# Two half chunks of the last dense expert moved behind eight expert tiles, on one core

## The edit

All eight tiles now come ahead of chunks 11 and 12, in steps of two: two tiles' up products, then the down products of the two before. Chunk 11's up product stands between the down products of tiles 5 and 6, both chunks' down products at the end. The tiles' down results rotate over three banks instead of two, chunk 12's up results have banks of their own, and the waits follow the banks. The first four blocks are stored once the last tile is added, the next two once chunk 11 is added.

```diff
@@ -55,7 +55,7 @@
 
 
     BY_POOL = DENSE
-    ADDITIONS = [("chunk", 10), ("tile", 0), ("tile", 1), ("chunk", 11)] + [("tile", t) for t in range(2, ALWAYS)] + [("chunk", 12)] \
+    ADDITIONS = [("chunk", 10)] + [("tile", t) for t in range(ALWAYS)] + [("chunk", 11), ("chunk", 12)] \
         + [("tile", t) for t in range(ALWAYS, RARE)]
     added_before, so_far = {}, 0
     for unit in ADDITIONS:
@@ -301,14 +301,15 @@
             return dense_w[:, dense_of(k), 2 * P:3 * P]
 
         def up_bank(k):
-            return 2 + 4 * (k % 2) if k < FIRST_PAIR else 2
+            return 2 + 4 * (k % 2) if k < FIRST_PAIR else (2, 6)[k - FIRST_PAIR]
+
 
 
         def tile_up_bank(t):
-            return bank[6 + t % 2][:, 0:2 * P]
+            return bank[(6, 7, 2, 3, 6, 7, 6, 7)[t] if t < ALWAYS else (6, 7)[t % 2]][:, 0:2 * P]
 
         def tile_down_bank(t):
-            return bank[t % 2][:, 0:D]
+            return bank[(0, 1, 5)[t % 3] if t < ALWAYS else t % 2][:, 0:D]
 
         def down_bank(k, b):
             if k < FIRST_DENSE:
@@ -355,8 +356,9 @@
             count = sp.value_load(tile_list[2:3, RARE:RARE + 1], min_val=0, max_val=RARE)
             more_groups(0)
 
-            sp.wait_ge(added, added_before[("chunk", CHUNKS - 1)])
+            sp.wait_ge(added, added_before[("chunk", FIRST_PAIR)])
             sp.dma_start(o_dram[:, halves(0), :], acc_blocks[:, halves(0), :]).then_inc(stored, 16)
+            sp.wait_ge(added, added_before[("chunk", FIRST_PAIR + 1)])
             sp.dma_start(o_dram[:, twos(2), :], acc_blocks[:, twos(2), :]).then_inc(stored, 16)
             sp.wait_ge(added, ADDED_ALWAYS)
             sp.dma_start(o_dram[:, twos(3), :], acc_blocks[:, twos(3), :]).then_inc(stored, 16)
@@ -531,11 +533,9 @@
             gate_dense(8)
             share(10)
             gate_dense(9)
-            rare_silu(0)
-            rare_silu(1)
+            for t in range(ALWAYS):
+                rare_silu(t)
             share(11)
-            for t in range(2, ALWAYS):
-                rare_silu(t)
             share(12)
 
             act.wait_ge(list_ready, 1)
@@ -770,18 +770,14 @@
             rare_hid(1)
             dve.wait_ge(dense_gates_ready, 1)
             add_dense(10)
+            for t in range(2, ALWAYS):
+                rare_hid(t)
+                add_rare(t - 2, to[t - 2])
             share(11)
-            add_rare(0, to[0])
-            add_rare(1, to[1])
-            rare_hid(2)
-            rare_hid(3)
+            add_rare(ALWAYS - 2, to[ALWAYS - 2])
+            add_rare(ALWAYS - 1, to[ALWAYS - 1])
+            share(12)
             add_dense(11)
-            add_rare(2, to[2])
-            for t in range(4, ALWAYS):
-                rare_hid(t)
-                add_rare(t - 1, to[t - 1])
-            share(12)
-            add_rare(ALWAYS - 1, to[ALWAYS - 1])
             add_dense(12)
 
             def more_groups(g):
@@ -916,8 +912,11 @@
 
 
             def share_up(k):
-                if k >= 2:
-                    pe.wait_ge(hid_ready, k if k > FIRST_PAIR - 1 else k - 1)
+
+                if k >= FIRST_PAIR:
+                    pe.wait_ge(r_hid_ready, (4, ALWAYS)[k - FIRST_PAIR])
+                elif k >= 2:
+                    pe.wait_ge(hid_ready, k - 1)
                 h = half_of(k)
                 pe.wait_ge(x2nT_ready[h], 2 - h)
                 if k >= FIRST_DENSE:
@@ -933,11 +932,12 @@
                     pe.wait_ge(list_ready, 1)
                     pe.wait_ge(tile_gates_ready, 1)
 
-                if k >= FIRST_DENSE + DENSE:
-                    if k < CHUNKS - 1:
-                        pe.wait_ge(gated_ready, HALF * (k - FIRST_DENSE - 1))
-                    else:
-                        pe.wait_ge(added, HALF)
+                if k == 10:
+                    pe.wait_ge(gated_ready, HALF)
+                elif k == 11:
+                    pe.wait_ge(added, added_before[("tile", 5)] + 1)
+                elif k == 12:
+                    pe.wait_ge(added, added_before[("chunk", 10)] + HALF)
                 first = k >= FIRST_DENSE or k % HJ == 0
                 final = k >= FIRST_DENSE or k % HJ == HJ - 1
                 for b in blocks_of(k):
@@ -995,8 +995,10 @@
             def rare_up(t, off):
                 pe.wait_ge(tile_w_loaded[t % W_RING], 16 * (t // W_RING + 1))
 
-                if t < 2:
-                    pe.wait_ge(hid_ready, FIRST_DENSE + DENSE)
+                if t < 4:
+                    pe.wait_ge(hid_ready, FIRST_DENSE + DENSE + t // 2)
+                elif t < 6:
+                    pe.wait_ge(r_hid_ready, t - 3)
                 else:
                     pe.wait_ge(r_hid_ready, t - 1)
                 xt = x2nT[:, bass.ds(off, S)]
@@ -1006,10 +1008,17 @@
 
             def rare_down(t):
                 pe.wait_ge(r_hid_ready, t + 1)
-                if t >= 2:
+
+                if t < 2:
+                    pe.wait_ge(acc_ready, 2)
+                elif t == 2:
+                    pe.wait_ge(gated_ready, 2 * HALF)
+                elif t < ALWAYS:
+                    pe.wait_ge(added, added_before[("tile", t - 3)] + 1)
+                elif t == ALWAYS:
+                    pe.wait_ge(added, ADDED_ALWAYS)
+                else:
                     pe.wait_ge(added, added_before[("tile", t - 2)] + 1)
-                else:
-                    pe.wait_ge(acc_ready, 2)
                 nc.tensor.matmul(tile_down_bank(t), tile_hid[:, t % 3, :], tile_w[:, t % W_RING, 2 * P:3 * P], start=True, stop=True)\
                     .then_inc(r_down_done, 1)
 
@@ -1024,18 +1033,16 @@
             rare_up(0, off[0])
             rare_up(1, off[1])
             share_down(10)
+            for t in range(2, ALWAYS, 2):
+                rare_up(t, off[t])
+                rare_up(t + 1, off[t + 1])
+                rare_down(t - 2)
+                rare_down(t - 1)
             share_up(11)
-            rare_down(0)
-            rare_down(1)
-            rare_up(2, off[2])
-            rare_up(3, off[3])
+            rare_down(ALWAYS - 2)
+            rare_down(ALWAYS - 1)
+            share_up(12)
             share_down(11)
-            rare_down(2)
-            for t in range(4, ALWAYS):
-                rare_up(t, off[t])
-                rare_down(t - 1)
-            share_up(12)
-            rare_down(ALWAYS - 1)
             share_down(12)
 
             def more_groups(g):
```

## The computation

```python
def swiglu(x, w1, w2, w3):
    return silu(x @ w1) * (x @ w2) @ w3

x = x + tanh(g_xattn) * attention(ctx, ctx, layernorm(x))
h = layernorm(x)
scores = sigmoid(h @ router_w)
top_idx = top_k(scores + expert_bias, 2)
gates = sum(one_hot(top_idx, 16) * scores[top_idx])
y = swiglu(h, shared_w1, shared_w2, shared_w3)
for e in range(16):
    y += swiglu(h, routed_w1[e], routed_w2[e], routed_w3[e]) * gates[:, e]
out = x + tanh(g_ffn) * y
```

## The kernel as it stood

| | |
|---|---|
| median of 3 runs | 74.22 us (73.93 to 74.92) |
| the profiled execution's own time | 73.88 us |
| its span, first to last instruction | 72.2 us |
| mean granted clock of TensorE | 0.985 |
| busy: PE, DVE, ACT, POOL | 60.9, 38.8, 26.0, 11.7 us |

### One profiled run, no edit

The page is one execution under the profiler, slowest core; times in us unless marked ns, Lnnn a source line. Parts: engine busy times, 40 slices in busy tenths (PEclk is TensorE's granted clock), DMA queues, the critical chain, the costliest instruction groups (busy, mean ns, idle before and its releaser), DMA issues.

```text
span 72.2 us, 1153 instructions
## 1 busy us (share of the span) xinstructions
PE 60.9 (84%) x341; PEld 42.9 (60%) x342; DVE 38.8 (54%) x159; ACT 26.0 (36%) x71; POOL 11.7 (16%) x26
## 2 busy tenths in 40 slices
PE   1997998596979995999999999999999999996200
PEld 0335877574744564576984577475676998884100
DVE  2074824688332259833569795864730398765300
ACT  0334858043738930044411323031156823332000
POOL 4005099804100000140000000000005260000000
PEclk9999999999999999999999999999999999999985
DMA  0898470000000000000000000610698300000560
GB/s 0 229 321 203 119 313 24 0 0 0 0 0 9 0 0 5 0 0 0 0 0 0 0 0 5 189 37 0 198 283 250 145 5 0 0 0 5 148 157 13
DMA packets 5084, 4.80 MB, mean 66 GB/s; under 512 B 336, under 2 KB 4816, under 8 KB 5072
## 3 DMA queue, kind: packets, MB, share of 16 engines
q1 hardware_dynamic: 3984, 3.93, 17.8%
q10 hardware_dynamic: 1088, 0.74, 3.6%
HBM read 4.15 MB, written 0.52 MB: 65 GB/s over the span
## 4 chain that ended last, share of the span: by engine, by line
PE 72%; DVE 9%; DMA 4%; issue 3%; ACT 3%; POOL 1%; DVEq 0%; POOLq 0%
PE bank L944 15%; PE bank L927 15%; PE bank L928 14%; DMA x_sb<-in_x_dram 4%; PE bank L831 3%; PE bank L827 3%; PE bank L1013 3%; PE bank L822 2%; PE bank L965 2%; PE bank L836 2%; PE bank L848 2%; PE bank L1005 2%; PE bank L1004 2%; DVE hid L648 2%; PE bank L807 1%
## 5 line engine op out<-in xcount | busy, mean ns | idle before, releaser
L648 DVE TENSOR_TENSOR hid<-silu_t,bank 128x512 f32<-128x512 f32 (+1 forms) x13 | 8.4, 645 | 9.8 <-ACT silu_t L484 8.5
L484 ACT ACTIVATE silu_t<-bank 128x512 f32<-128x512 f32 (+1 forms) x13 | 7.3, 563 | 15.3 <-PE bank L928 15.3
L944 PEld LDWEIGHTS bank<-shared_sb,hid 128*128 128x128 f32 x64 | 8.1, 191 | 3.7 <-issue 1.9
L944 PE MATMUL bank<-shared_sb,hid 128*128 128x128 f32 x64 | 8.7, 280 | 0.9 <-DVE hid L648 0.9
L927 PE MATMUL bank<-x2nT,shared_sb 128*128 128x512 f32 x16 | 8.3, 603 | 0.6 <-ACT x2nT L475 0.6
L928 PE MATMUL bank<-x2nT,shared_sb 128*128 128x512 f32 x16 | 8.2, 592 | 0.0
L376 POOL TENSOR_TENSOR rstd<-var_eps,neg_half 128x4 f32<-128x4 f32 x4 | 4.1, 1018 | 21.3 <-DVE var_eps L557 21.3
L807 PE MATMUL bank<-warm_rows 128*128 128x512 bf16 x14 | 5.3, 530 | 1.6 <-DVE warm_rows L578 1.5
L410 POOL TENSOR_TENSOR acc<-acc,gated 128x512 f32<-128x512 f32 x2 | 2.5, 1270 | 24.9 <-ACT gated L494 24.9
L928 PEld LDWEIGHTS bank<-x2nT,shared_sb 128*128 128x128 f32 x16 | 3.0, 190 | 3.8 <-issue 3.8
L944 PEld LDWEIGHTS bank<-dense_w,hid 128*128 128x128 f32 x32 | 4.1, 191 | 1.9 <-issue 1.0
(11 more groups left out here) (135 smaller groups left out, 103.1 us busy)
## 6 DMA issues: line engine op xcount, KB each, us to landing
tile_w<-in_routed_w_dram SPq DMA_DIRECT2D x8, 192.0 KB, 3.6
shared_sb<-in_shared_w_dram SPq DMA_DIRECT2D x1, 768.0 KB, 4.5
dense_w<-in_routed_w_dram SPq DMA_DIRECT2D x2, 192.0 KB, 2.5
params<-in_attn_params_dram ACTq DMA_DIRECT2D x1, 265.0 KB, 4.1
ctx_sb<-in_ctx_dram SPq DMA_DIRECT2D x1, 256.0 KB, 4.0
x_sb<-in_x_dram SPq DMA_DIRECT2D x1, 256.0 KB, 5.6
ctx_sb<-in_ctx_dram ACTq DMA_DIRECT2D x1, 256.0 KB, 5.8
out_dram<-acc SPq DMA_DIRECT2D x1, 256.0 KB, 2.6
```

The lines of the kernel that those rows point to most:

```text
L484: nc.scalar.activation(silu_t[:, k % 2, columns(k)], bank[up_bank(k)][:, columns(k)], ACT.Silu).then_inc(silu_ready, 1)
L648: nc.vector.tensor_tensor(hid[:, k % HID_RING, columns(k)], silu_t[:, k % 2, columns(k)], bank[up_bank(k) + 1][:, columns(k)], ALU.mult)\
L944: last = nc.tensor.matmul(down_bank(k, b)[:, b * P:(b + 1) * P], hid[:, k % HID_RING, b * P:(b + 1) * P], down_weights(k), start=first and ...
```

## Forecast, written ahead of the run

The prediction took TensorE as the path at the kernel's end. Gains of 0.54 and 0.45 us less 0.2 us left 0.8 us, plus 0.3 us for stores: 1.1 us off 74.22, so 73.1 us, range 72.3 to 73.9.

## Timing with the edit

The edit saved 1.5% of the run time.

The changed kernel took 73.18 us (median of 13 runs) beside 74.01 us of the kernel before (13 runs), 0.83 us less. The ratio is 0.9853, with a 95% interval of 0.9824 to 0.9882, which is 1.09 us less. In a second session the ratio was 0.9887 (0.9850 to 0.9925), 0.84 us less.

The account below looks back on a forecast made before the run.

Parts of the forecast that it names:

- The waits in the tile loop: TensorE, old tile loop: down products waiting for VectorE lose 0.27 us twice; steps of two remove 0.54 us.
- new wait at tile 6: Tile 6's up product needs the bank that tile 4's product on VectorE frees; estimated cost 0.2 us.
- Chunk 11's down product in the last wait: Half a chunk's down product moves into TensorE's wait before chunk 12's down product and is hidden: about 0.45 us.
- The sum of the two: Tile-loop and chunk 11 gains, less new waits, make the last addition 0.8 us earlier.
- The stores: End of kernel: first two stores issued earlier and further apart, so the last lands sooner; 0.3 us of a 1.2 us difference.
- VectorE falling behind: Three steps of two each wait 0.5 us for VectorE, giving 74.7 us; slower by over 2% had chance 0.04.

## Afterwards

### Why the prediction was right, and which of its terms were off

The prediction was 73.1 us, 1.1 us less than 74.22, made of 0.8 us for the last addition and 0.3 us for the stores. Measured were a median of 73.18 us and, by the ratios of two sessions, 1.09 and 0.84 us less. The main cause: TensorE stood still for less time between the tiles and ahead of the last chunk, so that the last addition ended 0.67 us earlier, counted from the start of chunk 10's down product (10.14 us against 10.81). The rest, 0.4 us by the first session and 0.2 us by the second, comes after the last addition, with stores that are issued 1 us apart instead of close together; how it comes about stays open. The mechanism on TensorE was the one predicted. That the total came so close is in part luck: the old loop's loss (0.54 us for 1.0) and the new wait's (0.2 us for 0.55) were both put too small, which left their difference nearly right, and the last wait's gain was put at twice its size.

The old kernel's tile loop, from its chain and, in the last line, from the timeline of TensorE (L928 the end of a chunk's up product, L927 the start of the next one's, L1013 a tile's down product):

```profile
58.54 0.45 PE bank L928 x2
...
60.91 0.49 PE bank L1013 x2
...
64.65 0.43 PE bank L927 x2
```

```profile
60.91 0.49 PE L1013 MATMUL bank<-tile_w,tile_hid 128*128 128x128 f32 x2 [0.15 <-DVE tile_hid L672]
```

- **The waits in the tile loop** were put at 0.54 us, less 0.2 us for a new wait at tile 6: 0.34 us net. On the old chain, chunk 11's up product ended at 58.99 us and chunk 12's began at 64.65. In these 5.66 us lay seven tile down products of 0.22 us, six up products of 0.45 and a half chunk's down product of 0.45, 4.7 us, so 1.0 us was lost. On the new chain the six up and six down products between 58.11 and 62.67 us, 4.0 us of work, took 4.56: 0.56 us was lost. Net 0.4 us. Both sides of the sum were too small. The old loop lost 0.27 us three times, not twice, and some 0.15 us more at tile 2. The new wait cost 0.55 us, not 0.2, and it is two waits: tile 6's up product waits for tile 4's product on VectorE and tile 7's for tile 5's. TensorE is shown idle for only 0.11 us, but the first products behind the waits took 0.48 and 0.40 us instead of 0.22. With both waits removed by exchanging the banks of the last two tiles and the two chunks, the kernel took 0.9810 of the old time instead of 0.9853, and the last addition came another 0.5 us earlier.
- **Chunk 11's down product in the last wait** was put at 0.45 us. This is the term that was mis-sized most: it gave 0.2 us. The old gap of 0.91 us already had tile 7's down product in it, 0.22 us, and the change took that out as it put 0.45 us in. Idle time fell from 0.69 to 0.47 us.
- **The sum of the two** came to 0.6 to 0.7 us for the last addition instead of 0.8.
- **The stores** were put at 0.3 us, for a last store that lands sooner when those before it are issued earlier and further apart. Without its first two stores the old kernel ran 0.33 us faster (ratio 0.9956, 0.9927 to 0.9985), while the changed one without them was as fast as with them (0.9848 against 0.9853). So the size holds as far as the intervals tell. The mechanism is not settled. The last store landed 3.8 us after its issue in the old kernel and 3.0 in the changed one, but in another execution of the changed kernel it took 4.3, and alone it took 3.2 and 4.1 us. The issue itself explains little: the last store was issued within 0.1 us of the last addition in both kernels, and its issue took 0.48 us in the old one and 0.37 in the changed one. Putting the first two stores of the changed kernel together again cost 0.2 us, within the uncertainty.
- **VectorE falling behind**, the named way to a slower kernel, did not come about, but it is near. (Its 74.7 us was not worked out: three waits of 0.5 us are 1.5 us, which on 74.22 is 75.7.) With chunk 11 moved and the tiles still one by one, the kernel was 0.99 us slower than the old one: TensorE waited 1.06 us for tile 2's product, which stood behind six additions on VectorE, and chunk 11 was what used to fill that time. The change has two things that make the move harmless: the steps of two put tiles' up products there instead, and VectorE makes tile 2's product ahead of two of the six additions. Which of them does it was not run apart. The terms do not add up part by part, as the prediction's sum took them to: the move alone lost 0.99 us, the steps alone gave 0.42 us at the last addition and 0.13 us in the time (not clear of zero), both together gave 0.84 to 1.09 us.
- **Moving chunk 11 was not needed for TensorE.** With steps of two, chunk 11 in its old place and chunk 12's product ahead of the last two additions, the last addition came 0.35 us earlier than in the changed kernel; with the exchanged banks the moved order is another 0.2 us ahead of that (9.59 us against 9.77). The time of the version with chunk 11 in its old place was no better than the changed kernel's as far as its interval tells (0.9898, 0.9841 to 0.9956). Its three stores all come behind the last tile's addition; that this is why is likely but not shown. What the move itself brought is that the first store goes out earlier, while chunks 11 and 12 finish: at 65.25 us instead of 66.68.

### What to carry to other kernels

When work is moved out of a wait to fill another, list what fills each wait before and after: here the wait at the end lost 0.22 us of filling as it got 0.45, and the wait at the front, left empty and with the old order on VectorE, cost 1 us. Behind a wait, count the slower first product too (0.48 us instead of 0.22), and try another assignment of banks first: this one cost nothing and gave the best version, 0.9810. An earlier last addition need not show in full in the time: what the stores behind it take varied by more than 1 us between executions.

### What the runs showed of the hardware that was not expected

- A wait of TensorE costs more than the idle time that the chain shows: two waits for VectorE, with 0.11 us shown idle, cost 0.55 us, because the first product behind each took 0.48 and 0.40 us instead of 0.22. The granted clock was 1.00, the 2.4 GHz level, over the whole stretch.
- The same store of 128 KB at the end of the program, issued by SP, landed 2.8 to 4.4 us after its issue in different profiles, and 3.2 and 4.1 us with no other store before it. The first store, 256 KB, took 2.4 to 2.7 us in all but one, where it took 3.5.
- This spread goes with transfers of the instruction queue q8, which move 16 KB each. Within 3.5 us of the first store's issue, nine of the 14 profiles have one of them and five have two. With one, a last store issued by SP landed after 2.8 to 3.8 us; with two, after 4.1 to 4.4 us in three profiles, and in the other two (in one of them ScalarE issued the last store) it was the second store that took 4.4 and 4.6. The five executions were 1.4% or more above the fastest of their kernel, the nine at most 0.6%. Whether these transfers hold the stores up, or both have another cause, was not tested. The queue between 66 and 70 us, for two executions of the changed kernel (74.06 us, last landing 4.3; then 72.78 us, 3.0), with packets, MB and share of the DMA engines' time:

```profile
q8 instruction: 2, 0.03, 6.1%
```

```profile
q8 instruction: 1, 0.02, 2.0%
```

- The issue of a store by SP took 0.37 to 0.41 us when it was the first or 0.3 us or more had passed since the end of the one before. When it began within 0.06 us of that end it took 0.48 to 0.72 us, and 1.72 and 1.38 us in one execution.
- Two additions on VectorE, the second waiting for the first one's signal, start 0.56 us apart (64.82 and 65.38 us), 0.20 us of it idle, while a product and an addition that don't wait for each other start 0.27 us apart.
